# Softmax sums of an 8-wide cross attention: one selector matmul and four wide reciprocals instead of short matmuls and one narrow reciprocal

### What is the reference?

```python
# x: (8, 100, 128), context: (8, 1444, 96); 16 heads of 8
q, k, v = x @ Wq, context @ Wk, context @ Wv        # split into heads
attn = einsum('bhqd,bhkd->bhqk', q, k) * 8 ** -0.5
attn = softmax(attn, axis=-1)
out = einsum('bhqk,bhkd->bhqd', attn, v)
x = out.reshape(8, 100, 128) @ Wo + bo + x
```

### What was edited?

The turning, the narrow reciprocal and the 16 broadcast matmuls go. One matmul with a 128x128 selector (ones in row 32j+16 for the columns 32j to 32j+31) writes the sums, spread over the partitions, into bank 7, out of which the weighted sums have been copied. VectorE inverts them in four pieces of 128x100 into O8: the first before the last maximum of the pass, the others before the first three maxima of the next pass; the product follows before the fourth. The first weighted sum of the next batch waits for the four reciprocals. The waits that guarded bank 3 go. GpSimd builds the selector once in each cross attention; it takes the place of columns that the Qleft buffers now share.

```diff
+        QL = sb("QL", [128, 832], F32R, e8c)
+        Qleft = [QL[:, 256 * p:256 * p + 320] for p in range(3)]
+        sel = sb("sel", [128, 128], F32, e8c)
...
                     if s == RECIP - 1:
                         wait(pe, "pv_copied8", go, 1)
-                        if mxs:
-                            wait(pe, "nm_split8", gm, 1)
-                        else:
-                            wait(pe, "on8", go, 0)
-                        for e in range(4):
-                            last = pe.matmul(PS[0:S, 3, GQ + 4 * e:GQ + 4 * e + 4], osb[:, S * e:S * (e + 1)], sumrow,
-                                             start=True, stop=True)
-                        last.then_inc(sem("sums8"), 1)
-                    if s == RECIP + 1:
-                        wait(pe, "rec8", go, 1)
-                        for e in range(4):
-                            for j in range(4):
-                                last = pe.matmul(PS[32 * j:32 * j + 32, 3, S * e:S * (e + 1)],
-                                                 rec[:, e, j:j + 1].broadcast_to([S, 32]), ident[0:S, 0:S],
-                                                 start=True, stop=True, skip_group_check=True)
-                        last.then_inc(sem("bcast8"), 1)
+                        pe.wait_ge(sem("sel_built"), n + 1)
+                        pe.matmul(PS[:, 7, 0:GQ], sel[:, :], osb[:, :], start=True, stop=True).then_inc(sem("bcast8"), 1)
...
             if c == 0:
-                wait(pe, "pv_copied8", go, 0)
+                wait(pe, "rec8", go, 0)
...
-                if out and s == RECIP:
-                    wait(dve, "sums8", go, 1)
-                    dve.reciprocal(rec[:, :, :], PS[0:S, 3, GQ:GQ + 16].rearrange("p (e j) -> p e j", j=4))\
-                       .then_inc(sem("rec8"), 1)
+                if out and s == UNITS - 1:
+                    dve_recip8(dve, go, i - 1, 0)
+                if i >= 2 and s < 3:
+                    dve_recip8(dve, go - 1, i - 2, s + 1)
+                if i >= 2 and s == 3:
+                    dve_norm8(dve, go - 1, i - 2)
...
-            if out:
-                wait(dve, "bcast8", go, 1)
-                dve.tensor_tensor(O8[:, :, cols(i - 1)], osb[:, :].rearrange("p (c q) -> p c q", q=S),
-                                  PS[:, 3, 0:GQ].rearrange("p (c q) -> p c q", q=S), ALU.mult).then_inc(sem("on8"), 1)
+            if i == B:
+                for c in range(1, 4):
+                    dve_recip8(dve, go, B - 1, c)
+                dve_norm8(dve, go, B - 1)
+
+        def dve_recip8(dve, go, b, c):
+
+            wait(dve, "bcast8", go, 1)
+            dve.reciprocal(O8[:, c, cols(b)], PS[:, 7, S * c:S * (c + 1)]).then_inc(sem("rec8"), 1)
+
+        def dve_norm8(dve, go, b):
+
+            wait(dve, "rec8", go, 4)
+            dve.tensor_tensor(O8[:, :, cols(b)], osb[:, :].rearrange("p (c q) -> p c q", q=S), O8[:, :, cols(b)], ALU.mult)\
+               .then_inc(sem("on8"), 1)
```

More of the change, by code:

```diff
@@ L127, in build @@
         osb = sb("osb", [128, GQ], F32, e8c)
-        Qleft = [sb(f"Qleft{p}", [128, 320], F32R, e8c) for p in range(3)]
-        rec = sb("rec", [S, 4, 4], F32, e8c)
+        QL = sb("QL", [128, 832], F32R, e8c)
+        Qleft = [QL[:, 256 * p:256 * p + 320] for p in range(3)]
+        sel = sb("sel", [128, 128], F32, e8c)
         mx8 = sb("mx8", [128, QT, 3], F32, e8c)
@@ L186, in build @@
             ctx_loaded1=16, cn_loaded=16,
-            kproj=4, vproj=3, smax8=UNITS, nmT8=1, st8=4 * NT, pv8=NT, sums8=1, bcast8=1,
+            kproj=4, vproj=3, smax8=UNITS, nmT8=1, st8=4 * NT, pv8=NT, bcast8=1,
             scored1=UNITS, turned1=TURNS, pv1=TURNS, bcast1=4,
@@ L193, in build @@
             self_exp=4, self_pt=1, self_out64=4,
-            kl_done=4, max_read8=UNITS, nm_ready8=2, nm_high8=1, nm_split8=1, rec8=1, on8=1,
+            kl_done=4, max_read8=UNITS, nm_ready8=2, nm_high8=1, nm_split8=1, rec8=4, on8=1,
             max_read1=UNITS, shift1=QT, low1=TURNS, sum1=4, rec1=4, on1=4,
@@ L201, in build @@
             sync="ctx_loaded8 kcat_loaded mrow_loaded8 ctx_loaded1 cn_loaded",
-            tensor="kproj vproj smax8 nmT8 st8 pv8 sums8 bcast8 scored1 turned1 pv1 bcast1 self_scores self_turned self_pv",
+            tensor="kproj vproj smax8 nmT8 st8 pv8 bcast8 scored1 turned1 pv1 bcast1 self_scores self_turned self_pv",
             scalar="kh_done v_copied exp8 pv_copied8 exp1 high1 pv_copied1 self_exp self_pt",
@@ L498, in pe_iter8 @@
                         wait(pe, "nm_split8", gm, 0)
-                        if i >= 1:
-                            wait(pe, "on8", go, 0)
                     pe_key(pe, n, gp, k, 3)
@@ L1377, in ones_v @@
                     pool.memset(Vaug[p][:, :], 1.0).then_inc(sem("ones_v"), 1)
-                    pool.memset(Qleft[p][:, :].bitcast(F32), 0.0).then_inc(sem("zero_q"), 1)
+                    pool.memset(QL[:, 256 * p:256 * p + 256].bitcast(F32), 0.0).then_inc(sem("zero_q"), 1)
                 pool.wait_ge(sem("zero_q"), 3 * (n + 1))
@@ L1382, in ones_v @@
                     pool.wait_ge(sem("ones_k"), 3 * n + p + 1)
+                pool.wait_ge(sem("const_in"), 16)
+                pool.tensor_copy(sel[:, :].rearrange("p (j e) -> p j e", e=32), sumrow.unsqueeze(2).broadcast_to([128, 4, 32]))\
+                    .then_inc(sem("sel_built"), 1)
             credit(pool, "gpsimd")
```

### Where does the old version spend its time?

One profiled execution on the slowest core, in us unless ns is written; L12 is line 12 of the kernel. 1 busy time (PEld: TensorE's weight loads), 2 busy tenths in 40 slices (PEclk: granted clock), 3 DMA queues, 4 the chain that ended last, 5 costly groups with the idle time before them and its releaser, 6 DMA issues.

```text
span 2314.2 us, 39334 instructions
## 1 busy us (share of the span) xinstructions
PE 2163.5 (93%) x15408; PEld 1533.6 (66%) x15408; DVE 1277.8 (55%) x2326; ACT 1209.2 (52%) x3210; POOL 392.6 (17%) x340
## 2 busy tenths in 40 slices
PE   6999998989899999999999888999999887999998
PEld 4666665555777777777766566666656565666665
DVE  5666760342666766676642446666612537666651
ACT  1465653561666666666632814565640641655663
POOL 5001000121222112211001750101000562001000
PEclk9999998999999999999999989999989998999999
DMA  3324212001000000000001024232100004242300
GB/s 98 80 55 92 50 40 88 1 1 30 20 21 14 18 11 21 21 11 1 1 1 48 2 58 96 51 82 66 40 1 31 1 10 98 50 98 51 79 11 8
DMA packets 20934, 89.95 MB, mean 39 GB/s; under 512 B 5866, under 2 KB 6414, under 8 KB 20366
## 3 DMA queue, kind: packets, MB, share of 16 engines
q1 hardware_dynamic: 20494, 87.25, 15.5%
q0 software_dynamic: 256, 0.19, 0.0%
HBM read 33.33 MB, written 0.41 MB: 15 GB/s over the span
## 4 chain that ended last, share of the span: by engine, by line
PE 76%; DVE 9%; ACT 7%; issue 3%; DMA 3%; SPq 1%; POOL 1%; ACTq 0%; DVEq 0%; POOLq 0%
PE PS L519 10%; PE PS L953 10%; PE PS L286 9%; PE PS L941 9%; PE PS L557 8%; PE PS L926 6%; PE PS L427 5%; DVE mx L615 4%; PE PS L292 3%; ACT PT L580 3%; PE PS L458 2%; PE PS L439 2%; PE PS L700 2%; PE PS L430 2%; ACT Pe L780 1%
## 5 line engine op out<-in xcount | busy, mean ns | idle before, releaser
L615 DVE TENSOR_REDUCE mx<-PS 128x1 f32<-128x482 f32 (+1 forms) x936 | 562.2, 648 | 262.9 <-PE PS L427 166.8
L580 ACT ACTIVATE PT<-PS 128x400 f32<-128x400 f32 (+1 forms) x1152 | 502.4, 518 | 330.8 <-PE PS L519 330.5
L519 PE MATMUL PS<-Qbd,Kcat 128*128 128x400 f32 (+1 forms) x1152 | 402.2, 389 | 20.7 <-ACT PT L580 17.1
L427 PE MATMUL PS<-Kcat,Qbd 128*128 128x482 f32 (+1 forms) x864 | 366.3, 440 | 18.5 <-DMA Kcat<-kl 8.0
L519 PEld LDWEIGHTS PS<-Qbd,Kcat 128*128 128x128 f32 (+1 forms) x1152 | 212.9, 186 | 160.7 <-ACT PT L580 116.0
L996 DVE TENSOR_REDUCE mx<-PS 128x1 f32<-128x482 f32 (+3 forms) x312 | 205.0, 657 | 170.7 <-PE PS L941 170.7
L975 ACT ACTIVATE P<-PS,shift 128x482 f32<-128x482 f32 (+1 forms) x288 | 189.7, 660 | 91.9 <-DVE shift L1000 91.9
L982 ACT ACTIVATE Ph<-PS 128x512 fp32r<-128x512 f32 (+4 forms) x312 | 178.9, 576 | 107.1 <-PE PS L926 106.9
L557 PE MATMUL PS<-PT,Vaug 128*32 128x200 f32 (+1 forms) x4608 | 228.4, 339 | 0.0
L1005 DVE TENSOR_TENSOR Pl<-PS,Ph 128x512 fp32r<-128x512 f32 (+4 forms) x312 | 205.1, 660 | 15.8 <-ACT Ph L982 15.7
L427 PEld LDWEIGHTS PS<-Kcat,Qbd 128*128 128x128 f32 x864 | 163.3, 193 | 64.3 <-issue 23.0
(11 more groups left out here) (150 smaller groups left out, 3028.1 us busy)
## 6 DMA issues: line engine op xcount, KB each, us to landing
Kcat<-kh SPq DMA_DIRECT2D x192, 180.5 KB, 3.9
Kcat<-kl SPq DMA_DIRECT2D x96, 180.5 KB, 5.2
ctxT<-in_ctxT SPq DMA_DIRECT2D x24, 541.5 KB, 4.2
raw<-in_ctxN SPq DMA_DIRECT2D x8, 576.0 KB, 3.6
raw<-in_ctxT SPq DMA_DIRECT2D x8, 541.5 KB, 4.1
WF<-in_wf SPq DMA_DIRECT2D x1, 4096.0 KB, 13.0
W<-in_w SPq DMA_DIRECT2D x1, 2688.0 KB, 8.9
W<-in_w SPq DMA_DIRECT2D x1, 1664.0 KB, 7.6
```

The lines of the kernel that those rows point to most:

```text
L427: last = pe.matmul(out, Qbd[r][:, t // 3, q0:q0 + 128], Kcat[r][:, t // 3, part], start=True, stop=True)
L519: pe.matmul(PS[0:TC[c], 4 + k % 3, 0:GQ], Kcat[po][:, g, TO[c]:TO[c] + TC[c]], Qbd[po][:, g, :], start=True, stop=True).then_inc(sem("st8" ...
L580: act.activation(pt_of(c)[0:TC[c], GQ * g:GQ * (g + 1)], PS[0:TC[c], 4 + k % 3, 0:GQ], ACT.Exp, scale=S8).then_inc(sem("exp8"), 1)
L615: dve.tensor_reduce(mx8[0:rows, u // 3, u % 3:u % 3 + 1], PS[0:rows, u % 3, 0:MC[u % 3]], AX.X, ALU.max).then_inc(sem("max_read8"), 1)
```

### How long did it take before?

| what | before |
|---|---|
| median of 3 runs | 2320.46 us (2315.28 to 2320.93) |
| profiled execution | 2315.99 us, span 2314.2 us, mean granted TensorE clock 0.966 |
| busy: TensorE / VectorE / ScalarE / GpSimd | 2163.5 (93%) / 1277.8 (55%) / 1209.2 (52%) / 392.6 us (17%) |
| row maxima, line 615, VectorE | 936, mean 648 ns |
| sums turned, line 534, and spread, line 541, TensorE | 192 and 768 instructions |
| product with the inverted sums, line 619, VectorE | 24, mean 570 ns |
| end of the last cross attention, from the first matmul of line 534 to the end of line 619 | 2276.01 to 2279.63 us |

### What happened to the run time?

New time over old: 1.0112, so slower.

The changed kernel took 2341.39 us (median of 4 runs, 2340.14 to 2348.72), against 2320.03 us for the kernel before: a ratio of 1.0112, with a 95% interval of 1.0093 to 1.0131. It became slower by 21 us. The profiled execution took 2341.99 us with a span of 2340.2 us, 26.0 us more than the span before, at the same mean granted clock of 0.966.

A forecast was written before the change was run, and what follows sets the result against it. The prediction took VectorE's added reciprocals and product among the row maxima to stall TensorE's score banks. Terms of 20, 2 and 2 us gave 24 us, cut to 20 us over 2319 us: 2340 us, between 2321 and 2358 us.

The forecast's parts named there:

- The freed TensorE time: Seam between two batches: about 1 us freed just before a transfer into Qbd that arrives no sooner; counted as nothing.
- The price of a reciprocal: VectorE: 4.6 ns a column, so 100 columns should take some 0.63 to 0.70 us, extrapolated from 8 and 16 columns.
- The stall: First two layers' seams: TensorE's seventh unit awaits the fourth maximum, 1.7 us less 0.3; 14 seams at 1.4 us are 20 us.
- The third layer: Its 7 seams: the longer wait for the transfer hides more, 0.3 us each, 2 us.
- The ends of the layers: Three layer ends, where four reciprocals run with nothing beside them: together 2 us.
- The discount: The sum of 24 us cut to 20 us for slack that later steps may give back.
- the three terms: 20 us for the first two layers' seams, 2 us for the third's, 2 us for the layer ends: 24 us.

### Why was the prediction right?

The changed kernel is slower by 21 us because VectorE's wide reciprocals stand ahead of the row maxima that free TensorE's score banks. The change's own trace shows a new TensorE wait of 16.6 us for those maxima. With the reciprocals alone left out, a pass of the first layer fell from 41.40 to 40.12 us, just under the 40.26 before, that wait disappeared, and the whole kernel fell from 1.0112 to 0.9938 of the time before (part of that is shorter layer ends and a higher granted clock, a mean of 0.972 against 0.967). With four idle reciprocals alone added to the old kernel, the same pass grew from 40.26 to 41.45 us, as it does under the change. With only the product moved seven steps later, it was 40.90 us. The mean granted clock of the change is that of the kernel before, 0.967, so the loss is not clock. I had predicted 2340 us, and 2341.39 was measured.

The freed TensorE time: I counted nothing for the 1 us or so at each seam between two batches, because the transfer that stores the split maxima into Qbd arrives no sooner. That held. TensorE worked 11.1 us less and waited 12.8 us longer for that transfer. Without the reciprocals the change makes a pass of the first layer only 0.13 us shorter. I had not seen that emptying a seam can cost clock: the old kernel without its broadcast matmuls came out 0.44% slower than with them, at a mean granted clock of 0.959 instead of 0.967.

The price of a reciprocal: I extrapolated 0.63 to 0.70 us for 100 columns from rows of 8 and 16 columns. Among the maxima each took 0.77 us; the four in a row at the end of a layer took 2.69 us together, 0.67 us each:

```profile
2302.43 2.69 DVE L610 RECIPROCAL YS<-PS 128x100 f32<-128x100 f32 x4 [27.36 <-PE PS L527]
2305.15 0.57 DVE L615 TENSOR_TENSOR YS<-osb,YS 128x400 f32<-128x400 f32 x1
```

From 16 columns (240 ns) to 100 (761 ns) a column costs 6.2 ns, not the 4.6 ns that I had read between 8 and 16.

The stall: I had the fourth maximum free the bank of the seventh unit and hold TensorE for 1.7 us, less 0.3 us of waits that were there already, 1.4 us a seam. The trace bears this out: at a seam of the first layer the seventh unit began 8.20 us after the split of the maxima instead of 6.79, 1.41 us later. The lag builds up over units five, six and seven, which wait 0.17, 0.34 and 0.38 us by TensorE's matmul rows and more by its weight loads. Some of it is regained, and a pass grows by 1.0 to 1.2 us at most seams of the first two layers and by about 2 us at the last seam of the first and third of the three layers (3.6 us in the second, where that pass shows a granted clock of 0.95); the pass behind it has no key projection, which may be why. Summed over seven seams, and with what the clock changed in single passes, the first two layers lost 8.3 and 9.1 us (predicted 20 us together) and the third 3.7 us (predicted 2 us), of which its last seam alone cost 2 us.

The third layer: I had the longer wait for the transfer hide more there. In the kernel before it lets TensorE go 3.6 to 3.9 us after the split at five of the seven seams (3.9 us behind the split at 2128.16 us), against 2.7 us in the first layer. More of the first reciprocals fits into that time, and some of its seams cost nothing. That is what I had said, without a reason for the late transfer. The trace shows what is different at just these five seams: GpSimd issues a transfer of mask rows beside it, at the split at 2128.16 us this one:

```profile
2128.98 0.55 POOL L642 DMA_DIRECT2D Kcat<-in_cmask  x1
```

At the first and the last seam of the layer it issues none, and TensorE is let go after 2.6 and 2.7 us. No run left that transfer out, so that it is the cause is not shown.

The ends of the layers: I predicted 2 us for the three together. From the first matmul on the sums to the end of the product the last one grew from 3.62 to 4.27 us, 0.65 us. From the end of ScalarE's copy to the end of the product the three took 3.22, 3.47 and 3.67 us before and 4.33 us each after, 2.6 us more together.

The discount: I took 4 us off for slack that later steps might give back. The profile has no sign of it, as the passes of the first layer stay longer to the end of the layer. In the profiled executions the three terms come to 17.4, 3.7 and 2.6 us, 23.7 us where I had summed 24: the first two layers were put too high, the third layer and the ends too low, and the errors cancel. The medians differ by 21 us and the profiled spans by 26, so the runs' own spread is as large as the discount. The runs bear out the mechanism; that the forecast lies within 2 us of the median is in part luck.

### What carries over to other kernels?

Before time is taken from the busiest engine at a seam, look at what ends its next wait: if a transfer does, the freed time becomes waiting, and it can even cost clock. When work moves to an engine with a lower busy share, place it by that engine's order of instructions: 3 us of VectorE work ahead of the maxima that free three banks cost over 1 us a pass, while a product of 0.56 us, moved seven steps later, got back nearly all of its price. An idle copy of the suspected work, added to the old kernel, tells the price of the move without the move.

### What did the runs show of the hardware?

A reciprocal of 128x100 on VectorE took 761 ns on average, 6.2 ns for each column beyond 16, while a maximum over 482 columns took 648 ns, 1.3 ns a column. The Trainium skill, in "VectorE: DVE Perf Modes", section "First, the fixed hardware budget", states that Reciprocal runs as an iterative divide with a repeat count of 8. No run here shows that count; the trace shows that a column of a reciprocal costs more than four times as much as a column of a maximum.

TensorE's granted clock depended on how the seam was filled. In the old kernel without its broadcast matmuls, where eight instructions of 4 columns, two score matmuls and a wait of 0.74 us stand at a seam of the first layer, 13 of 21 passes showed a granted clock of 0.96 or less, and passes at 0.96 took 1.2 us longer than one at 1.00. With four matmuls of 112 columns in that gap it was 4 of 21, as many as in the kernel before with its broadcast. Under the change, with the selector matmul of 400 columns and a wait of 0.79 us, it was 6 of 21, and the passes of the first layer behind the first one ran at 1.00.
